# Zero products on TensorE during the load of an attention block, and high weight parts first in two projections

## What was changed

TensorE computes products of a tile of zeros (`mod_acc`, cleared at the start) into a score bank that no result uses at that time: five 128x128x512 products before the first wait, one before the third transpose step of the first batch, and half of one before the fourth. The tiles k1 and v0 take their eight products with high weight parts first and the four with low parts last. The eight of v0 run before the first scores, its last four in the second round, each after its own block of the low part. ScalarE splits Wv before Wk. The statistics of the second batch are divided over rounds 0 and 1, and its transposes and splits come one round later, two of the transposes in round (1, 0).

```diff
-        NORM_AT = {(0, 1): (1, 0), (0, 2): (1, 1), (0, 3): (1, 2), (1, 0): (1, 3)}
+        NORM_AT = {(0, 2): (1, 0), (0, 3): (1, 1), (1, 0): (1, 2)}
+        NORM_TOO = {(1, 0): (1, 3)}
...
             if m == 0:
-                return ((("k", 1, 0, 12), ("v", 0, 0, 12)), (("v", 1, 0, 12), ("v", 2, 0, 12)),
+                return ((("k", 1, 0, 12),), (("v", 0, 8, 12), ("v", 1, 0, 12), ("v", 2, 0, 12)),
                         (("v", 3, 0, 12),), (("q", 2, 0, 12),))[q]
...
+        HI_DONE = (1, 3, 2)
...
                 passes = [(kb, wt, h) for kb in range(KB) for wt, h in parts]
+                hi_first = (kind, m) in (("k", 1), ("v", 0))
+                if hi_first:
+                    passes = ([(kb, wt_hi, h) for kb in range(KB) for h in (ht_hi, ht_lo)]
+                              + [(kb, wt_lo, ht_hi) for kb in range(KB)])
...
-                    elif kind in "qk" and m == 1:
+                    elif (kind, m) == ("q", 1):
                         pe.wait_ge(s["w_split_lo"], w + 1)
-                    elif (kind, m) == ("v", 0):
-                        pe.wait_ge(s["v_split"], 1)
+                    elif hi_first:
+                        pe.wait_ge(s["w_split_hi"], HI_DONE[w])
...
+                    if (kind, m) == ("k", 1) and i == 2 * KB:
+                        pe.wait_ge(s["w_split_lo"], w + 1)
+                    if (kind, m) == ("v", 0) and i >= 2 * KB:
+                        pe.wait_ge(s["v_lo_done"], kb + 1)
...
+            def keep_running(n, cols=H):
+                for _ in range(n):
+                    nc.tensor.matmul(s_bank[3][:, 0:cols], t["mod_acc"][:, 0:P], t["mod_acc"][:, 0:cols],
+                                     start=True, stop=True)
+
+            pe.wait_ge(s["mod_added"], 1)
+            keep_running(5)
             pe.wait_ge(s["ident_loaded"], 16)
...
+            keep_running(1)
             norm_transposes(0, 2)
+            keep_running(1, H // 2)
             norm_transposes(0, 3)
             for kb in range(KB):
                 project("q", 0, 3 * kb, 3 * kb + 3)
                 project("k", 0, 3 * kb, 3 * kb + 3)
             project("q", 1, 0, 3 * KB)
+            project("v", 0, 0, 2 * KB)
...
+                    if (m, q) in NORM_TOO:
+                        norm_transposes(*NORM_TOO[m, q])
...
             evac_qk(0, 1)
+            split_hi(2)
             split_hi(1)
-            split_hi(2)
...
                         if m == 0:
-                            for tt in range(NT):
-                                norm_stats(1, tt)
-                            norm_aggregate(1)
-                            add_v_bias(0)
+                            norm_stats(1, 0)
+                            norm_stats(1, 1)
+                        if m == 1:
+                            split_norm(1, 1)
                     if q == 1:
                         if m == 0:
+                            add_v_bias(0)
+                            norm_stats(1, 2)
+                            norm_stats(1, 3)
+                            norm_aggregate(1)
                             add_v_bias(1)
...
-                        if m == 0:
-                            split_norm(1, 0)
                     if q == 3:
                         if m:
                             normalize_output(m - 1)
                         else:
-                            split_norm(1, 1)
+                            split_norm(1, 0)
...
             for kb in range(KB):
-                ins = nc.gpsimd.tensor_tensor(w_lo[2][:, kb, :], w_raw[2][:, kb, :], w_hi[2][:, kb, :].bitcast(F32),
-                                              ALU.subtract)
-            ins.then_inc(s["v_split"], 1)
+                nc.gpsimd.tensor_tensor(w_lo[2][:, kb, :], w_raw[2][:, kb, :], w_hi[2][:, kb, :].bitcast(F32),
+                                        ALU.subtract).then_inc(s["v_lo_done"], 1)
```

More of the change, by code:

```diff
@@ L203, in stage_attention @@
         s_bank, turn_bank, pr, vo = bank[0:HG], bank[HG:HG + 2], bank[6], bank[7]
-        names = ("w_loaded0 w_loaded1 w_loaded2 head_loaded0 head_loaded1 tables_loaded w_split_hi w_split_lo v_split head_hi head_lo x_loaded stats_done aggr_done "
+        names = ("w_loaded0 w_loaded1 w_loaded2 head_loaded0 head_loaded1 tables_loaded w_split_hi w_split_lo v_lo_done head_hi head_lo x_loaded stats_done aggr_done "
                  "vareps_done rstd_done normed pr_done qk_free v_free bv_loaded turned turn_free ht_hi_done ht_split swapped "
@@ L295, in turn_uses @@
                         yield ("norm",) + NORM_AT[m, q]
+                    if (m, q) in NORM_TOO:
+                        yield ("norm",) + NORM_TOO[m, q]
                     if (m, q) in MOD_AT:
@@ L685, in evac_turn @@
                     evac_norm(*NORM_AT[m, q])
+                    if (m, q) in NORM_TOO:
+                        evac_norm(*NORM_TOO[m, q])
                 elif (m, q) in MOD_AT:
@@ L750, in split_lo @@
             def split_lo(w):
-                dve.wait_ge(s["w_split_hi"], w + 1)
+                dve.wait_ge(s["w_split_hi"], HI_DONE[w])
                 cols = w_rest[w]
@@ L1131, in _ @@
             pool.wait_ge(s["rotated"], 2)
-            pool.wait_ge(s["w_split_hi"], 3)
+            pool.wait_ge(s["w_split_hi"], HI_DONE[2])
             for kb in range(KB):
-                ins = nc.gpsimd.tensor_tensor(w_lo[2][:, kb, :], w_raw[2][:, kb, :], w_hi[2][:, kb, :].bitcast(F32),
-                                              ALU.subtract)
-            ins.then_inc(s["v_split"], 1)
+                nc.gpsimd.tensor_tensor(w_lo[2][:, kb, :], w_raw[2][:, kb, :], w_hi[2][:, kb, :].bitcast(F32),
+                                        ALU.subtract).then_inc(s["v_lo_done"], 1)
             for m in range(M):
```

## The computation

```python
mod = (silu(c) @ wmod).reshape(4, 6, 1, -1)          # shift, scale, gate for each half
h = layernorm(x) * (1 + ca) + sa
q, k, v = h @ Wq + bq, h @ Wk + bk, h @ Wv + bv      # 16 heads of 32; q and k get RoPE
attn = softmax(q @ k.T / sqrt(32)) * tril            # the mask comes after the softmax
x = x + ga * ((attn @ v) @ Wo + bo)
h = layernorm(x) * (1 + cb) + sb
# feed-forward: Hadamard transform, up and gate (512 to 2048), silu(gate) * up,
# Hadamard transform, down (2048 to 512)
x = x + gb * ffn(h)
```

## Where the time went without the edit

| what | before |
|---|---|
| median of three runs | 1013.54 us |
| profiled execution, its own time | 1016.41 us |
| its span | 1014.7 us |
| TensorE busy | 964.6 us (95%) |
| VectorE busy | 681.6 us (67%) |
| ScalarE busy | 431.0 us (42%) |
| GpSimd busy | 336.9 us (33%) |
| mean granted TensorE clock | 0.991 |

### One profiled run, no edit

One profiled execution on the slowest core, in us unless ns is written; L12 is line 12 of the kernel. 1 busy time (PEld: TensorE's weight loads), 2 busy tenths in 40 slices (PEclk: granted clock), 3 DMA queues, 4 the chain that ended last, 5 costly groups with the idle time before them and its releaser, 6 DMA issues.

```text
span 1014.7 us, 15019 instructions
## 1 busy us (share of the span) xinstructions
PE 964.6 (95%) x5337; PEld 722.5 (71%) x5337; DVE 681.6 (67%) x1117; ACT 431.0 (42%) x1028; POOL 336.9 (33%) x445
## 2 busy tenths in 40 slices
PE   5899999999999999888899999999999999999998
PEld 2666666656666666666588888888888888888886
DVE  5778787898787887878564545555545454554787
ACT  3488888888888886336411111111110111111100
POOL 1579588587697766663200000000000000000000
PEclk9999999999999999999999999999999999999999
DMA  7302400511203501531230210212102103000242
GB/s 286 125 1 95 136 12 18 193 43 58 90 12 95 191 29 63 198 83 34 60 61 2 42 21 1 43 21 35 29 1 41 21 1 54 10 1 1 84 138 91
DMA packets 110539, 63.84 MB, mean 63 GB/s; under 512 B 89257, under 2 KB 92141, under 8 KB 108929
## 3 DMA queue, kind: packets, MB, share of 16 engines
q1 hardware_dynamic: 108176, 59.18, 20.9%
q10 hardware_dynamic: 2160, 3.67, 1.0%
q0 software_dynamic: 128, 0.03, 0.0%
HBM read 47.11 MB, written 15.75 MB: 62 GB/s over the span
## 4 chain that ended last, share of the span: by engine, by line
PE 52%; DVE 4%; issue 1%; ACT 1%; POOL 1%; POOLq 0%; DVEq 0%; ACTq 0%
PE bank L1478 32%; PE bank L1500 16%; PE bank L1444 1%; PE bank L1417 1%; DVE stats L1648 1%; PE bank L1185 1%; DVE gab L1754 1%; PE bank L1431 0%; POOL arena L1869 0%; POOLq L1213 0%; POOL z L1874 0%; DVE shift L1659 0%; DVE h_lo L1697 0%; ACT arena L1576 0%; ACT tile_b L1565 0%
## 5 line engine op out<-in xcount | busy, mean ns | idle before, releaser
L1599 ACT ACTIVATE act_f<-bank,ffn_scale 128x512 f32<-128x512 f32 x64 | 44.1, 689 | 390.7 <-PE bank L1478 390.7
L950 DVE TENSOR_REDUCE neg_max<-bank 128x1 f32<-128x512 f32 x256 | 158.7, 681 | 53.0 <-PE bank L514 53.0
L696 ACT ACTIVATE probs<-bank,neg_max 128x512 f32<-128x512 f32 x256 | 174.7, 698 | 13.6 <-DVE neg_max L950 12.9
L1711 DVE SCALAR_TENSOR_TENSOR act_f<-bank,ffn_scale,act_f 128x512 f32<-128x512 f32 x64 | 48.0, 751 | 171.5 <-PE bank L1478 170.9
L677 ACT ACTIVATE probs_t<-bank 128x128 f32<-128x128 f32 (+3 forms) x256 | 106.3, 445 | 46.7 <-PE bank L538 46.4
L538 PEld LDWEIGHTS bank<-ident,probs 128*128 128x128 f32 x640 | 74.5, 141 | 69.7 <-issue 54.7
L538 PE MATMUL bank<-ident,probs 128*128 128x128 f32 x640 | 106.3, 281 | 4.1 <-ACT ht_f L647 2.4
L1108 POOL TENSOR_SCALAR_AFFINE_SELECT probs_t<-probs_t 128x128 f32<-128x128 f32 x256 | 83.0, 334 | 80.8 <-ACT probs_t L677 79.4
L1500 PE MATMUL bank<-wdn_hi,pair_x_hi 128*128 128x512 f32 x256 | 99.9, 390 | 1.5 <-DVE h_lo L1697 1.5
L1478 PE MATMUL bank<-h_hi,wug_hi 128*128 128x512 f32 x256 | 100.6, 393 | 0.0
L1500 PE MATMUL bank<-wdn_lo,pair_x_hi 128*128 128x512 f32 x256 | 99.6, 389 | 0.0
(11 more groups left out here) (235 smaller groups left out, 1791.5 us busy)
## 6 DMA issues: line engine op xcount, KB each, us to landing
tile_a<-in_L_attn_x SPq DMA_DIRECT2D x4, 1024.0 KB, 6.7
wdn<-in_L_ffn_W_down SPq DMA_DIRECT2D x4, 1024.0 KB, 4.7
tile_b<-in_L_wmod SPq DMA_DIRECT2D x4, 1024.0 KB, 5.8
wd_d<-wdn SPq DMA_DIRECT2D x4, 1024.0 KB, 9.1
raw_ug<-in_L_ffn_W_up SPq DMA_DIRECT2D x28, 128.0 KB, 2.9
raw_ug<-in_L_ffn_W_gate SPq DMA_DIRECT2D x28, 128.0 KB, 3.2
raw_dn<-wd_d SPq DMA_DIRECT2D x56, 64.0 KB, 2.2
attn_d<-attn_out SPq DMA_DIRECT2D x12, 256.0 KB, 2.0
```

What stands on the lines that cost most here:

```text
L696: nc.scalar.activation(probs[:, u % HG, :], s_bank[u % HG][:], ACT.Exp, bias=neg_max[:, m % 2, u:u + 1], accum_out=row_sum[:, m % 2, u:u + ...
L950: nc.vector.tensor_reduce(neg_max[:, m % 2, u:u + 1], s_bank[h][:], AX.X, ALU.max, negate=True).then_inc(s["neg_max_done"], 1)
L1599: nc.scalar.activation(act_f[:, ib % 2, :], g_bank[ib % 2][:], ACT.Silu, scale=fs[:, 1, e * EB + ib:e * EB + ib + 1]).then_inc(s["silu_don ...
L1711: nc.vector.scalar_tensor_tensor(out=f, in0=u_bank[ib % 2][:], scalar=fs[:, 0, e * EB + ib:e * EB + ib + 1], in1=f, op0=ALU.mult, op1=ALU. ...
```

## Timing with the edit

The kernel now needs 0.6% less time.

The kernel after takes 1007.97 us (median of four runs, 1007.22 to 1008.69), against 1013.54 us before (four runs, 1013.46 to 1015.77): 5.57 us less. The ratio is 0.994, with a 95% interval from 0.9922 to 0.9957.

What follows compares the result with a forecast made beforehand. Past 50 us TensorE is 91 to 100% busy in the first attention group, so time won earlier should carry to the end. The terms 1.6 + 1.0 + 3.0 = 5.6 us gave 1007.9 us, range 1004.5 to 1011.3.

Steps and rivals of the forecast that it cites:

- The first q and k tiles, 1.6 us: Group 0's q and k tiles: eight products at half clock return to full clock if zero products keep it up, 1.6 us.
- The modulation product, 1.0 us: Product at the start, 5.66 us, about 3.5 at the later pace; 1.0 of the 2.1 us counted.
- The wait for GpSimd, 3.0 us: Second scores no longer behind value products waiting for GpSimd's split: 5.1 us sooner, 4.2 won, 3.0 counted.
- the four deferred low-part products: Low-part products coming after the second scores, priced at 0.9 us, leaving 4.2 us won.
- The full clock of the key tile behind the first scores: Key tile begun at 34.49 us should take 2.7 us instead of 4.5, as value products keep the clock.
- the chain of row maxima and exponentials: With the statistics spread around it, holds the fourth scores by about 1.2 us, so 3.0 is counted.
- the main case: Expected outcome for the whole kernel: 5.6 us won, 1007.9 us; chance of faster by over 0.2% 0.88.
- the way to the slower side: Clock falls regardless, zero products block real ones, two transposes in one round and later splits stall the next group: 1014.5 us.

## Looking back

### Why the prediction was right

The cause of the gain has two parts. The five zero products at the start bring TensorE to full pace before the modulation product. It took 3.63 us in all four kernels that had the five, and 5.66, 5.87, 5.99 and 6.01 us in the four traces without them (two of these of the unchanged kernel). Without the five, and with the rest of the change, the scores of the attention stage start 2.2 us later. The second part is the new order of the products, together with the moved statistics: it fills a wait of 2.1 us before the first scores, keeps the key tile behind them at full clock, and takes the split of Wv on GpSimd out of the way of the second scores. Between the kernel with the zero products alone and the whole change it moves the scores forward by 2.9 us (75.97 to 73.10 us at the eighth step). By the times, the zero products alone took 1011.16 us, 2.55 less than the kernel before in its runs of the same series; the order and the moved statistics alone took 1010.92, 2.79 less; the whole change brought 5.57 (1013.54 to 1007.97).

The prediction said 1007.9 us, and the kernel took 1007.97, but not all its terms were right: it counted 1.6 + 1.0 + 3.0 us. Below, the lead is how much sooner a scores step starts than in a trace of the kernel before, and (m, q) is round q of group m.

**The first q and k tiles, 1.6 us: not shown to be the change's.** The prediction took a half-clock stretch from 20.6 to 24 us for a property of the kernel before, and for one that the zero products mend. A second profile of the unchanged kernel had a clock of 1.00 there, its first scores at 31.30 us instead of 32.73, and two kernels, one with none of the zero products and one with only the two that stand right ahead of these tiles, had it too. Those two products did nothing that shows: in the two kernels the scores start within 0.03 us of each other in the first eleven rounds. So of four profiles without the five products one had the stretch, and of four with them none; that the five make it rarer can't be excluded, but they can't be credited with 1.6 us in every run. The step that failed was to price a half-clock stretch of one profile as a sure cost. The Trainium skill, "TensorE: Matmul & The Clock Gate", in Part 1 on the clock gate, states that the number of products at the lower clock when a kernel warms up varies between runs of the same kernel. The two profiles of the unchanged kernel agree (5.66 and 6.01 us for the modulation product), and show a variation for a stretch 20 us into the program as well (0.50 and 1.00).

**The modulation product, 1.0 us: half of what it gave.** The prediction halved the 2.1 us because of the gap between the zero products and the real ones, and because the weights might land late. The five end at 8.10 us, TensorE then idles 0.87 us before the transposed rows, and the product still runs at full pace: 3.63 us, so 2.0 to 2.4 us less than without them. The weights make it wait only about 0.2 us (the group of weight loads at 11.90 us waited 0.53 us for them, against 0.31 elsewhere in the same product):

```profile
10.83 0.12 PEld L572 LDWEIGHTS bank<-wdn,silu_c 128*32 128x32 f32 x2 [0.31 <-DMA wdn<-in_L_wmod]
...
11.90 0.33 PEld L572 LDWEIGHTS bank<-wdn,silu_c 128*32 128x32 f32 x4 [0.53 <-DMA wdn<-in_L_wmod]
```

The two errors, one of up to 1.6 us too much and one of about 1.2 too little (2.2 us of lead against 1.0), nearly cancel. That the sum came within 0.1 us of the measured median is luck.

**The wait for GpSimd, 3.0 us: right, and in the main for the reason given.** The prediction had the second scores wait only for the exponentials, win 4.2 us net there and keep 3.0. They did wait for the exponentials (0.59 us). Counted from the first scores, the lead rose by 5.2 us at the second (8.90 - 3.69), fell by 0.7 at the third, behind the four deferred low-part products (priced at 0.9), and settled at 2.8 (6.46 - 3.69). Counted over the second profile of the kernel before it rose by 4.8 and settled at 2.3; against the kernel with the zero products alone, 2.9. With the low parts of the first value tile put back in front of the second scores, TensorE waited 0.71 and 1.17 us for GpSimd again, and the 2.8 shrank to some 0.65 us. The full clock of the key tile behind the first scores, which the prediction counted with it (2.7 us instead of 4.5, and 2.7 us it took), is worth little alone, because in the old order the next tile waits for GpSimd in any case. That it is full is the value products' doing: this key tile ran in part at half clock in all three traces where TensorE idled 2.1 us before the first scores, the one with zero products among them, and at full clock in all five where eight value products filled that wait.

**What was given back.** The prediction named the chain of row maxima and exponentials as what limits the fourth scores, and priced the loss at 1.2 us. The lead fell from 8.2 us at the third to 6.8 at the fourth, which waited 0.73 us for exponentials and, in the transposes before, 0.63 us for an eviction. A second loss was not priced in the main case: two transposes of the second batch share round (1, 0), and the lead fell from 7.4 to 6.2 us there. On ScalarE the second eviction (of the normalised tile out of its bank) is held up:

```profile
61.15 0.78 ACT L674 ACTIVATE ht_f<-bank,modc 128x512 f32<-128x512 f32 x1 [0.17 <-PE bank L499]
63.00 0.78 ACT L674 ACTIVATE ht_f<-bank,modc 128x512 f32<-128x512 f32 x1 [1.07 <-DVE pair_o_lo L817]
```

It stands idle for 1.07 us until VectorE has split the tile whose buffer it needs. This was the way to the slower side that the prediction described, and it took about 1.2 us, not all of the gain; by (1, 3) the lead is back at 6.5. The three other kernels in which two transposes share this round lost 1.2 to 1.3 us there too, and the two that leave the transposes in their old rounds lost nothing. The arrangement pays all the same. With the statistics, transposes and splits back in their old rounds the kernel took 1010.67 us against 1014.18 for the kernel before, and the settled lead was 4.1 us instead of 6.5: TensorE waited 2.02 us for a bias add behind the statistics on VectorE, and then ran at half clock (0.50 from 43 to 46 us). The moved statistics, which the prediction mentioned in half a sentence, are thus part of what makes the early second scores count.

**What is left open.** The interval of the ratio spans 4.4 to 7.9 us, and the traces of the unchanged kernel differ among themselves by 3.2 us of span, so the 0.2 us between the sum of the two parts and the whole can't be assigned, and neither can the share of the 5.57 us above the 4.5 to 4.8 that the second profile gives. No run tried fewer than five zero products at the start, nor the moved statistics without the new order, nor did one change alone the order in which ScalarE splits Wv and Wk or the order inside the key tile, whose wait of 0.62 us for the low part of Wk went away with the rest.

### What to carry to other kernels

When TensorE idles while inputs load, a few products of a cleared tile into a bank that nobody reads can bring it to full clock before the first real work; give them only time in which nothing real is ready. Where TensorE must wait for a split of weights, begin with the products of the part that exists and defer the rest past the next critical step: that fills one wait and takes another away, and here it needed the next engine in the chain (VectorE, with its statistics) cleared as well. Before a half-clock stretch is priced, look at a second profile of the same kernel.

### What the runs showed of the hardware

The granted clock of the stretches does not show TensorE's pace at the start of a program. From 9 to 15 us it reads 1.00 in the kernel before, yet the weight loads of the modulation product, one pair for each 512-column product, come 0.85 us apart and then 0.43 us:

```profile
11.46 0.18 PEld L550 LDWEIGHTS bank<-wdn,silu_c 128*32 128x32 f32 x2 [0.67 <-issue]
12.32 0.18 PEld L550 LDWEIGHTS bank<-wdn,silu_c 128*32 128x32 f32 x2 [0.67 <-issue]
...
13.96 0.12 PEld L550 LDWEIGHTS bank<-wdn,silu_c 128*32 128x32 f32 x2 [0.61 <-issue]
14.39 0.11 PEld L550 LDWEIGHTS bank<-wdn,silu_c 128*32 128x32 f32 x2 [0.32 <-issue]
```

In the kernel after they are 0.43 us apart from the first pair on. The same change of pace had come before them, within the zero products, whose weight loads go from 0.85 to 0.43 us apart:

```profile
4.42 0.34 PEld L558 LDWEIGHTS bank<-mod_acc 128*128 128x128 f32 x1 [0.52 <-issue]
5.28 0.28 PEld L558 LDWEIGHTS bank<-mod_acc 128*128 128x128 f32 x1 [0.52 <-issue]
...
6.22 0.19 PEld L558 LDWEIGHTS bank<-mod_acc 128*128 128x128 f32 x1 [0.24 <-issue]
6.66 0.19 PEld L558 LDWEIGHTS bank<-mod_acc 128*128 128x128 f32 x1 [0.24 <-issue]
```

The ratio of two is that of the clock's two levels, 1.2 and 2.4 GHz. The Trainium skill, "TensorE: Matmul & The Clock Gate", Part 1, says that the throttled state is the default one and that activity releases it; the pace of these loads agrees, and shows besides that products of zeros count as activity.

Half-clock stretches also moved about in code that no kernel changed. The granted clock from 390 to 395 us was 0.72 in the first profile of before and 1.00 in the second; between 405 and 415 us the kernel after had 0.82 and 0.84, where the first profile of before had 1.00 from 405 to 425 us and the second 0.54 from 410 to 415. The stretch before 24 us and the one at 390 us cost about 1.6 us each (eight products started 0.43 instead of 0.23 us apart), which is more than several of the effects studied here. The starts of the scores steps in the first eleven rounds showed differences of a few hundredths between two kernels; the total times did not.
